# Two attention layers, experts and a ternary FFN: the score shift and Exp in two parts of three chunks

## What was changed

The addition and Exp are each written as two instructions of three chunks, 121 x 1200 values. Each part counts its semaphore by one, so the two that wait for all of Exp wait for twice the count. ScalarE waits for the first part of the addition, takes Exp of it, and then waits for the second.

```diff
 def values(hg, b, dc):
     if dc == 0:
-        pe.wait_ge(sem(f"{p}_ex"), B * hg + b + 1)
+        pe.wait_ge(sem(f"{p}_ex"), 2 * (B * hg + b + 1))
...
 def exponential(b):
-    eng.wait_ge(sem(f"{p}_sb"), B * hg + b + 1)
-    nc.scalar.activation(Sb[b % 2][0:LP, :, :], Sb[b % 2][0:LP, :, :], ACT.Exp).then_inc(sem(f"{p}_ex"), 1)
+    for j in range(2):
+        eng.wait_ge(sem(f"{p}_sb"), 2 * (B * hg + b) + j + 1)
+        sb = Sb[b % 2][0:LP, 3 * j:3 * j + 3, :]
+        nc.scalar.activation(sb, sb, ACT.Exp).then_inc(sem(f"{p}_ex"), 1)
...
 def shift(b):
     dve.wait_ge(sem(f"{p}_mb"), B * hg + b + 1)
-    sb = Sb[b % 2][0:LP, :, :]
-    nc.vector.tensor_tensor(sb, sb, PS[0:LP, 5, 0:GW].unsqueeze(1).to_broadcast([LP, LC, GW]),
-                            ALU.add).then_inc(sem(f"{p}_sb"), 1)
+    for j in range(2):
+        sb = Sb[b % 2][0:LP, 3 * j:3 * j + 3, :]
+        nc.vector.tensor_tensor(sb, sb, PS[0:LP, 5, 0:GW].unsqueeze(1).to_broadcast([LP, 3, GW]),
+                                ALU.add).then_inc(sem(f"{p}_sb"), 1)

 def column_sums(b):
     sb = Sb[b % 2]
-    dve.wait_ge(sem(f"{p}_ex"), B * hg + b + 1)
+    dve.wait_ge(sem(f"{p}_ex"), 2 * (B * hg + b + 1))
```

## The computation

```python
q_r = jnp.einsum('bshq,hqr->bhsr', q_big, W_qr)
k_r = jnp.einsum('bld,hdr->bhlr', kv_r, W_kr)
scores = jnp.einsum('bhsr,bhlr->bhsl', q_r, k_r)
attn = jax.nn.softmax(scores, axis=-1)
ctx_c = jnp.einsum('bhsl,bld->bhsd', attn, kv_r)
...
x = x + _L0_xattn_ref(_layernorm(x, axis=-1), ctx_512, ...)
x = x + _L0_ffn_ref(_layernorm(x, axis=-1), ...)
x = x + _L1_xattn_ref(_layernorm(x, axis=-1), ctx_512, ...)
x = x + _L1_ffn_ref(_layernorm(x, axis=-1), ...)
```

## Baseline

| | |
|---|---|
| median of 3 runs | 3754.77 us (3753.9 to 3756.92) |
| the profiled execution's own time | 3757.65 us |
| its span in the profile | 3756.0 us |
| TensorE (PE) busy | 3514.9 us, 94% |
| weight loads (PEld) busy | 1831.4 us, 49% |
| VectorE (DVE) busy | 1645.7 us, 44% |
| ScalarE (ACT) busy | 858.7 us, 23% |
| GpSimd (POOL) busy | 793.9 us, 21% |
| mean granted TensorE clock | 0.972 of full speed |

### Profiler output for the unedited kernel

The page is one execution under the profiler, slowest core; times in us unless marked ns, Lnnn a source line. Parts: engine busy times, 40 slices in busy tenths (PEclk is TensorE's granted clock), DMA queues, the critical chain, the costliest instruction groups (busy, mean ns, idle before and its releaser), DMA issues.

```text
span 3756.0 us, 42823 instructions
## 1 busy us (share of the span) xinstructions
PE 3514.9 (94%) x16460; PEld 1831.4 (49%) x16461; DVE 1645.7 (44%) x1958; ACT 858.7 (23%) x1254; POOL 793.9 (21%) x745
## 2 busy tenths in 40 slices
PE   7799989989999969999999979999999999999999
PEld 4455455455445533333333345556555555554554
DVE  7664545446446461111111135526436155662561
ACT  1231032023013221111111124325144152220110
POOL 5600400220140002222222220000000002582670
PEclk9899999999999989999999989999999999999999
DMA  6621122122112267888888974525345243240320
GB/s 188 217 80 44 63 86 68 52 65 86 50 42 66 85 261 263 312 310 309 287 328 275 373 230 131 151 93 161 98 145 155 76 142 95 101 151 17 135 101 36
DMA packets 93027, 556.61 MB, mean 148 GB/s; under 512 B 11288, under 2 KB 11424, under 8 KB 74976
## 3 DMA queue, kind: packets, MB, share of 16 engines
q1 hardware_dynamic: 58288, 445.28, 33.4%
q0 software_dynamic: 31392, 93.76, 9.4%
q10 hardware_dynamic: 3216, 15.68, 1.2%
HBM read 517.62 MB, written 40.71 MB: 149 GB/s over the span
## 4 chain that ended last, share of the span: by engine, by line
PE 57%; issue 22%; DMA 7%; DVE 6%; POOL 4%; ACT 3%; SPq 1%; POOLq 0%; DVEq 0%; ACTq 0%
PE PS L1825 10%; PE PS L2144 9%; PE PS L911 7%; PE PS L1061 6%; PE PS L868 6%; DMA bias<-in_b 5%; PE PS L1849 5%; PE PS L2158 4%; POOL qrope L1398 4%; PE PS L848 2%; PE PS L894 2%; DVE Sb L1306 1%; PE PS L998 1%; ACT Sb L1160 1%; DMA kvT_d<-cT 1%
## 5 line engine op out<-in xcount | busy, mean ns | idle before, releaser
L911 PE MATMUL PS<-Sb,kvN 121*128 121x400 f32 (+1 forms) x1536 | 537.7, 500 | 0.0
L1825 PE MATMUL PS<-W,hT 128*64 128x512 f32 x2208 | 510.8, 605 | 17.1 <-DMA bias<-in_b 14.1
L868 PE MATMUL PS<-kvT,wkr 128*128 128x363 f32 x1024 | 358.0, 496 | 34.6 <-ACT Sb L1176 26.3
L911 PEld LDWEIGHTS PS<-Sb,kvN 121*128 121x128 f32 (+1 forms) x1536 | 285.2, 190 | 204.7 <-DVE rz L1322 3.6
L1398 POOL TENSOR_TENSOR qrope<-qrope,rt 128x400 f32<-128x400 f32 x192 | 209.3, 1112 | 793.8 <-DVE rt L1275 793.6
L2144 PE MATMUL PS<-xh,wq 128*128 128x400 f16 x2048 | 349.1, 334 | 0.9 <-DVE xh L1237 0.9
L1061 PE MATMUL PS<-wb,ctxl 128*128 128x512 f32 x768 | 331.7, 593 | 4.2 <-ACT ctxl L1088 4.2
L2100 POOL TENSOR_SCALAR gtq<-stg,thr 128x1024 f16<-128x1024 f32 x96 | 291.7, 3053 | 180.9 <-DMA stg<-in_F 131.9
L1918 DVE TENSOR_TENSOR gu<-PS,bias 128x512 f32<-128x512 f32 x69 | 47.7, 692 | 643.3 <-PE PS L1825 634.2
L1825 PEld LDWEIGHTS PS<-W,hT 128*64 128x64 f32 x2208 | 154.5, 139 | 312.1 <-issue 291.7
L868 PEld LDWEIGHTS PS<-kvT,wkr 128*128 128x128 f32 x1024 | 197.3, 201 | 170.4 <-issue 81.9
(11 more groups left out here) (284 smaller groups left out, 3866.4 us busy)
## 6 DMA issues: line engine op xcount, KB each, us to landing
W<-in_W SPq DMA_DIRECT2D x96, 2048.0 KB, 9.6
stg<-in_F SPq DMA_DIRECT2D x32, 1536.0 KB, 6.2
kvT<-kvT_d SPq DMA_DIRECT2D x64, 726.0 KB, 4.2
kvN<-kvN_d SPq DMA_DIRECT2D x64, 726.0 KB
absin<-in_F POOLq DMA_DIRECT2D x48, 512.0 KB, 4.7
hn<-in_F POOLq DMA_DIRECT2D x48, 512.0 KB, 4.9
wb<-in_WB SPq DMA_DIRECT2D x8, 2560.0 KB, 9.1
wc_h<-in_WC SPq DMA_DIRECT2D x32, 576.0 KB, 5.7
```

The source lines that it names most:

```text
L868: mm = nc.tensor.matmul(PS[:, 2 * u + n, 0:LH], wkr[:, dc, u, w:w + P], kvT[b % 2][:, dc, n * LH:(n + 1) * LH], start=dc == 0, stop=dc == ...
L911: mm = nc.tensor.matmul(PS[:, value_bank(b) + dc, 0:GW], kvN[b % 2][0:k, lc, dc * P:(dc + 1) * P], Sb[b % 2][0:k, lc, :], start=lc == 0, s ...
L1825: mm = nc.tensor.matmul(PS[g * BS:(g + 1) * BS, 2 + u % 2, :], hT2[k][:, c, half * BS:(half + 1) * BS], W2[:, q, o:o + N1], start=c == 0, ...
```

## On the chip

Run time went down by 1.0%.

The changed kernel takes 3716.67 us (median of 4 runs, 3714.37 to 3719.82), the kernel before 3755.85 us beside it: a ratio of 0.9896 with a 95% interval of 0.9879 to 0.9913. That is 39.2 us off (33 to 45 us by the interval), where 20.4 us were forecast.

A forecast was written before the change was run, and what follows sets the result against it. The addition and Exp pair was taken to bound the kernel at each head group's start and in its last two steps: 8 x 0.85 plus 16 x 0.85 is 20.4 us off, 3734 us, range 3717 to 3742.

The forecast's parts named there:

- the pair is not on the path in the middle steps: Middle softmax steps: TensorE always has queued work, addition and Exp end before it needs them; a shorter pair gives nothing.
- the wait for the late key copy at a group's start: Group start: the copy stands behind Exp on ScalarE, next scores wait 4.6 us, eight times; 8 x 0.85 us off.
- the wait for the scaling: Last two steps: column sums' matmul waits for VectorE's scaling, 22.8 us over 20 waits, two counted per group; 16 x 0.85 off.
- that for the score copies in the last two steps: Layer 1, last two steps: score copies behind Exp and an absolute value on ScalarE hold TensorE there too; no separate size.
- the way to a slower kernel: Engines disturb each other on the same buffer, overlap is lost: 24 x 0.33 = 8 us more, 3763 us; slower: 0.02.
- The size of one step: Addition and Exp in two parts end after 4.04 us instead of 4.85 plus about 0.04 us: 0.85 us earlier.
- the count of places: Three places in each of eight head groups, the start and two late steps: 8 x 0.85 plus 16 x 0.85 us.
- a spared clock fall: Group start, behind the 3.8 us wait: sparing the fall gives 2 to 3 us a group more, near 3714 us; chance 0.15.

## Afterwards

### Why the prediction was too cautious: the right mechanism, one place and one effect short

**The main cause.** The change makes Exp end 0.94 us earlier (3.95 us behind the start of the addition instead of 4.89 us). Each of the eight head groups runs through steps 0 to 7, one for each batch element. In the last two distances between steps, 5 to 6 and 6 to 7, called the late steps, all of it comes off, 15.0 us in the traces, and the shorter waits there also spare falls of TensorE's clock to half of full speed, which before cost some 9 us. Step 1, which the prediction had not counted, gives 5.9 us more. At a group's start, where the scores of step 1 wait for the late key copy (a copy of keys that stands behind Exp on ScalarE), the distance from step 0 to step 1 shrank by 2.2 us against one profile of the kernel before and by 6.1 us against the other. In all, the eight groups of the attention layers take 1005.4 us where those profiles had 1036.8 and 1041.7 us: 31 or 36 us of the 39.2 us measured, whose interval is 33 to 45 us. Of the rest I can say only that the stretch of the experts, which is not touched, took from 1011 to 1020 us from one profile to another.

**What was right.** The prediction said that the pair is not on the path in the middle steps: they took 18.28 us before and after. It named the wait for the late key copy at a group's start, eight times, and it shrank from 37.0 to 29.5 us. It named the wait for the scaling (VectorE's multiplication of the step before by the reciprocal of its sums) and that for the score copies in the last two steps, and both shrank: in layer 0 from 1.53 to 0.59 us, in layer 1 from 0.82 and 0.80 us to 0.59 us alone. The two engines do not disturb each other on the buffer, which was the way to a slower kernel: the halves take 1.40 us and 1.20 us, where 1.41 and 1.18 us had been worked out. With only the addition in two parts the kernel got slower, 3761.2 us, ratio 1.0017 (1.0008 to 1.0026), so the overlap is the gain.

**The size of one step**, 0.85 us, was slightly small: the second addition follows the first so closely that the pair takes 2.72 us and not 2.82 us. Over the 24 places that the prediction counted, one at each group's start and two late, that is worth 24 x 0.09 = 2.2 us.

**The step that failed first: the count of places.** The prediction took three places in each group, the start and the two late steps. Step 1 is a fourth, and its sign stood in the rows that the prediction used: of the 20 waits for the scaling it counted two for each group, 16, and the four left over were waits of 1.05 us in step 1 of layer 0. In layer 1 four of the 12 waits for the score copies, 0.67 us each, stand in step 1 as well. VectorE there does the reciprocal of step 0 (2.66 us) ahead of the addition, so Exp is late once more. The distance from step 1 to step 2 shrank from 153.2 to 147.3 us over the eight groups, 5.9 us, 0.54 us in a group of layer 0 and 0.92 us in one of layer 1, so in layer 0 not all of the 0.94 us comes off. Two kernels that had the parts in step 1 without the late steps show the same 147.3 us. Their times show it less plainly: with steps 0 and 1 alone the ratio was 0.998 (0.9971 to 0.999), and with the parts in steps 1 to 4 and 7 it was 1.0003 (0.9994 to 1.0012).

**The step that failed most: the clock, in the wrong place.** The prediction looked for a spared clock fall only at the start of a group, behind the long wait, gave it 0.15 and said that the wait stays long. That held: the granted clock there is 0.50 after the change as well. What it missed were the late steps, where waits of 1.53 us in layer 0, or of 0.82 and 0.80 us in layer 1, close behind each other, brought the clock down in five of the 16 late steps in one profile and in six in the other. Cut to 0.59 us in both layers, they brought it down nowhere. The late steps went from 283.9 and 284.9 to 260.5 us, 23.4 to 24.3 us, where Exp's earlier end explains 15.0 us (275.5 to 260.5 us where neither has a fall). That the idle time is the cause was shown by a kernel in which addition and Exp stay whole and TensorE does three small matmuls in each late step's wait for the scaling: no fall in any late step, 275.5 us for them, 8.4 or 9.4 us less, and 3744.4 us in all, ratio 0.997 (0.9959 to 0.9981). That Exp's earlier end brings both, the 15 us and the spared falls, was shown by the kernel with the two parts in steps 5 and 6 alone: 3732.6 us, ratio 0.9949 (0.9936 to 0.9963).

The sum: 20.4 us forecast, 2.2 us for the size of a step, 5.9 us for step 1 and some 9 us for the clock of the late steps make 37.5 us, beside the 39.2 us measured. That counts the start at its whole 7.5 us, of which the traces show 2.2 or 6.1 us in the distances. The low end of the forecast range, 3717 us, lies near the 3714 us given for a clock fall spared at the start. The falls there stayed, and that the time came out within 1 us of that end is luck.

The Trainium skill, page "TensorE: Matmul & The Clock Gate", section "Part 1: The HAM clock gate", says that the low clock is the default state, that activity lifts it, and that the moment at which it is lifted varies from run to run. For the falls, of which that sentence does not speak, the traces show the like: two profiles of the kernel before have the same waits to 0.1 us and their falls in different steps.

**What stays open.** How much of the 7.5 us at the start reaches the time. In the traces some of it does: with two parts in step 0 the eight distances from step 0 to step 1 sum to 156.7 to 158.7 us in three kernels, and with a whole step 0 to 160.6 to 169.9 us in six profiles; against the three of these whose step 0 is that of the kernel before (160.6, 160.9 and 164.8 us) that is 4.3 us on average. In the time it was not seen: with the two parts in step 0 alone the ratio was 1.0 (0.999 to 1.001). Whole late steps in that kernel are 0.13 us longer by themselves, some 2 us in all, and seven late steps had a fall in its profile. Why the distance shrinks by less than the wait was not shown. Nor was it shown why four more matmuls in that wait keep the clock up in layer 0 and not in two groups of layer 1; the one difference noted is a wait of 0.67 us for the score copies that stands close behind them in layer 1.

### What to carry to other kernels

Where two engines work on one tile after each other and a third waits for the end, cut the tile in two. Where the second engine is the faster one, as here, the gain is half of its time less what a cut costs on each engine, here 1.10 - 0.10 - 0.07 = 0.93 us of 4.89 us (0.94 us measured). It counts in steps where the wait ends last, though not always in full, so measure the distance between the same instruction of successive steps, before and after, rather than the largest waits alone. Price a wait of TensorE by what it does to the clock as well: here a wait of 1.5 us cost up to 1.7 us more behind it, and one of 3.7 us some 2 to 4 us (steps of 18.74 to 20.86 us, against 16.05 us in layer 0 and 16.96 us in layer 1 with the wait filled and no fall). Matmuls of no use in such a wait are cheap to try, but must fit it: six took 1.6 us too long, and four left falls.

### What the runs showed of the hardware that I had not expected

- Short waits are enough for a clock fall. With 1.53 us of idle time, or twice 0.8 us, the granted clock fell in some of the groups and not in others; with 0.59 us it fell in none of the late steps of five kernels. A single wait of 1.05 us, in step 1 of layer 0, brought no fall in any of six profiles, and one of 0.82 us none in the eight late steps of layer 1 with three added matmuls.
- TensorE kept busy with work of no use saved 15.7 us: the changed kernel with six more matmuls a group took 3700.96 us instead of 3716.67 us, and step 0 took 17.64 us in every group instead of 18.74 to 20.86 us.
- Two additions of 1200 columns, issued one behind the other, took 2.72 us where the single instruction of 2400 columns took 2.65 us: the cut costs VectorE 0.07 us and not the 0.16 us that the shapes of separate instructions suggest.
- An instruction that counts its semaphore by two begins later behind what it waits for: the addition 0.67 us behind the first spreading matmul instead of 0.60 us, Exp 0.09 us behind the addition instead of 0.03 us. A whole late step in such a kernel took 0.12 to 0.13 us longer (19.91 against 19.78 us). Why is not shown; it weakens every comparison of such a kernel by about 2 us.
